# Summing a graph's edges by superblocks of 256 rows in place of blocks of 128

### Which function is being tuned?

```python
xn = layernorm(x)
agg = segment_sum(edge_weight[:, None] * xn[dst], src, 6250)     # the edges
x = x + agg @ W.T + b + linear_attention(xn)                      # 8 heads, elu + 1
x = x + moe(layernorm(x))                                         # top 2 of 8 experts
```

### What was edited?

Edges are ranked and sorted by 25 superblocks of 256 rows. Rounding each superblock's runs up to whole tiles gives 842 tiles in place of 902. A tile's mask, its two scaled masks and its output are twice as wide: six matmuls and an addition of 512 elements a tile, through 3 output buffers of a whole bank in place of 6 of half a bank; the gathered rows have 8 buffers in place of 12. Side work comes in steps of 6 tiles in place of 7, and the weight split every third tile in place of every second. In the ranking, one-hots and placement copies number 25 in place of 49; VectorE takes 16 of the 28 indicators from GpSimd, and the computation of the gains moves from ahead of the counts into the placement loop. The statistics are taken tile by tile, the first 24 tiles ahead of the rest, and 24 of the last 50 sums and squares run inside the sort; x is loaded in 7 pieces.

```diff
+BR = 2 * P
+NB = -(-N // BR)
-RUNS = (E + NG * NT * (RUN - 1)) // RUN
-ETM = (RUNS + NT * (RPT - 1)) // RPT
-UG, HG, OG, BG, LEAD = 12, 8, 4, 6, 6
+RUNS = (E + NG * NB * (RUN - 1)) // RUN
+ETM = (RUNS + NB * (RPT - 1)) // RPT
+UG, RB, HG, OG, BG, LEAD = 12, 8, 6, 5, 3, 5
...
# rank
+    ON_GPSIMD = [g for g in range(NG) if g % 7 in (1, 3, 5)]
+    ON_VECTOR = [g for g in range(NG) if g not in ON_GPSIMD]
+    reach_at = [2 + g * 22 // NG for g in range(NG)]
...
-            v.link(e.tensor_scalar(blk_i, src, 7, None, ALU.logical_shift_right))
+            v.link(e.tensor_scalar(blk_i, src, 8, None, ALU.logical_shift_right))
             v.link(e.tensor_copy(blk16, blk_i))
-            for b in range(NT):
+            for b in range(NB):
                 e.tensor_scalar(onehot[:, b, :], blk16, number[:, b:b + 1], None, ALU.is_equal).then_inc(s_hot, 1)
...
-            for b in range(NT):
+            def indicate(n):
+                k = ON_VECTOR.index(n)
+                if k >= 2:
+                    e.wait_ge(s_dest, ON_VECTOR[k - 2] + 1)
+                e.tensor_scalar(ind_v[k % 2], kio, first_run[:, n:n + 1], None, ALU.is_ge).then_inc(s_ind, 1)
+            e.wait_ge(s_g, 15)
+            for b in range(NB):
                 e.wait_ge(s_pre, b + 1)
                 e.copy_predicated(place, onehot[:, b, :].bitcast(U16), prefix[b % 3][:, 0:EC]).then_inc(s_pos, 1)
-                if b in (1, 42, 45, 46):
-                    moments((1, 42, 45, 46).index(b))
-                if cleared <= b < cleared + 4:
-                    whole(b - cleared)
+                if b in (0, 2, 4):
+                    gains(b // 2)
+                if b in (5, 6, 7, 12):
+                    whole((5, 6, 7, 12).index(b))
+                if b == 18:
+                    moments(0)
+                for n in ON_VECTOR:
+                    if reach_at[n] == b + 1:
+                        indicate(n)
                 e.wait_ge(s_pos, b + 1)
...
+            for k in range(XC // 2 + 1):
+                e.wait_ge(s_x[k], 16)
+                n = range(k * XC, min(k * XC + XC, HALF))
+                for t in n:
+                    total(t)
+                for t in n:
+                    square(t)
+            deviation(0)
...
+            for f, t in rest[:EARLY]:
+                f(t)
...
# graph
-    turns, LOOPS, B0, PACE = ET // UG, ET // (2 * UG), 13, 7
+    turns, LOOPS, B0, PACE, EVERY = -(-ETM // UG), ET // (2 * UG), 13, 6, 3
...
-    out_ps = [c.bank[k // 2][:, k % 2 * D:k % 2 * D + D] for k in range(BG)]
+    out_ps = [c.bank[k] for k in range(BG)]
...
-                e.indirect_dma_start(out=rows[k], out_offset=None, in_=c.z_d,
-                                     in_offset=bass.IndirectOffsetOnAxis(ap=idx[u][:, k:k + 1], axis=0)).then_inc(s_row[k], 16)
+                if n >= RB:
+                    e.wait_ge(s_mm, n - RB + 1)
+                e.indirect_dma_start(out=rows[n % RB], out_offset=None, in_=c.z_d,
+                                     in_offset=bass.IndirectOffsetOnAxis(ap=idx[u][:, k:k + 1], axis=0)).then_inc(s_row[n % RB], 16)
...
-                    rows_of = c.acc[:, bass.ds(starts[t], D)]
+                    rows_of = c.acc[:, bass.ds(starts[t], 2 * D)]
...
-                    if t % 2 == 0:
-                        e.wait_ge(s_mm[k + 1], q + 1)
-                    e.scalar_tensor_tensor(out=rows_of, in0=out_ps[t % BG], scalar=c.gain, in1=rows_of,
-                                           op0=ALU.mult, op1=ALU.add).then_inc(s_add[k], 1)
+                    e.wait_ge(s_mm, tile + 1)
+                    e.scalar_tensor_tensor(out=rows_of, in0=out_ps[tile % BG], scalar=c.gain, in1=rows_of,
+                                           op0=ALU.mult, op1=ALU.add).then_inc(s_add, 1)
...
-                e.matmul(o, w[:, 0, :], rows[k][:, 0:D], start=True, stop=False)
-                e.matmul(o, w[:, 0, :], rows[k][:, D:2 * D], start=False, stop=False)
-                e.matmul(o, w[:, 1, :], rows[k][:, 0:D], start=False, stop=True).then_inc(s_mm[k], 1)
+                w, z = hot[n % HG], rows[n % RB]
+                for half in range(2):
+                    o, at = out_ps[n % BG][:, half * D:half * D + D], slice(half * P, half * P + P)
+                    e.matmul(o, w[:, 0, at], z[:, 0:D], start=True, stop=False)
+                    e.matmul(o, w[:, 0, at], z[:, D:2 * D], start=False, stop=False)
+                    l = e.matmul(o, w[:, 1, at], z[:, 0:D], start=False, stop=True)
+                l.then_inc(s_mm, 1)
```

More of the change, by code:

```diff
@@ L35 @@
 DEN_MIN = 1e-6
-MISC = 3888
+MISC = 3776
 REC = 2440
@@ L115, in build @@
         c.valid = k.take(1)
-        c.column16 = k.take(P, F16)
+        c.column16 = k.take(BR, F16)
         c.gscale, c.gain = k.take(2), k.take(1)
-        c.mean, c.rstd, c.nbias = (k.take(NT) for _ in range(3))
         c.scale = k.take(2)
@@ L143, in build @@
         experts(nc, c, A)
[L146 to L154, removed]
 def rank(nc, c, A):
@@ L162, in rank @@
     rec.t = c.rec[:, :].bitcast(F32)
-    hots = big.take(NT * EC, F16)
-    onehot = matrix(hots, NT, EC)
-    pick1 = matrix(big.take(NT * P, F16), NT, P)
+    hots = big.take(NB * EC, F16)
+    onehot = matrix(hots, NB, EC)
+    pick1 = matrix(big.take(NB * P, F16), NB, P)
     band = big.take(5 * P, F16)
@@ L171, in rank @@
     lo16 = blk16
-    blk_i = big.take(EC, I32)
+    blk_i, low_i, high_i = (big.take(EC, I32) for _ in range(3))
     int1, int2, int3 = (a.bitcast(I32) for a in (mask, upto, base))
-    kio = big.take(SC * P // RUN, F16)
-    ind = [big.take(SC * P // RUN, F16) for _ in range(2)]
+    KR = SC * P // RUN
+    kio = big.take(KR, F16)
+    ind_v, ind_g = ([big.take(KR, F16) for _ in range(2)] for _ in range(2))
     number = big.take(64)
@@ L182, in rank @@
     few = big.take(2, F16)
+    zeros = big.take(P * PC // 2)
+    ones_row = big.take(P)
+    most2, clamp, s_f, both = (big.take(4) for _ in range(4))
+    bits = big.take(2, I32)
+    eps = big.take(2)
+    src, dst, wgt = (big.take(EC, I32) for _ in range(3))
+    pieces = big.take(PC * EC * 2, F16).rearrange("p (k n a) -> p k n a", k=PC, a=2)
+    pairs = pieces.bitcast(I32)[:, :, :, 0]
+    slot_no = matrix(big.take(P * GT, F16), P, GT)
+    col_no = big.take(SC, F16)
+    junk = [matrix(big.take(D), 1, D) for _ in range(4)]
     ring = Arena(c.big, 32768)
@@ L197, in rank @@
     blk_row = rec.take(ET, I32)
[L199 to L208, removed]
     kconst, shifted = misc.take(NG * KG), misc.take(NG * KG)
@@ L212, in rank @@
     what = [misc.take(SC * PC, F16) for _ in range(4)]
-    st = matrix(misc.take(NT * 6), NT, 6)
-    var, std = misc.take(NT), misc.take(NT)
+    less, var, std, rstd, nbias = (misc.take(NT) for _ in range(5))
     wz = matrix(misc.take(DH * D), DH, D)
@@ L228, in rank, with passed, stored @@
     Z = NT // (NG // 4)
[L229 to L236, removed]
+    share = lambda i: range(i // 4 * Z + i % 4 * 2, i // 4 * Z + min(i % 4 * 2 + 2, Z))
+    XC = 7
+    HALF, EARLY = NT // 2, 26
+    def passed(e, sem, m):
         if m >= 2:
-            e.wait_ge(sems[m % 2], 64 * s.j + 16 * (m // 2) if m % 2 == 0 else 48 * s.j + 16 * (m // 2))
-        elif not s.fresh:
-            e.wait_ge(sems[m], 16 * (4 - m) * s.j)
+            e.wait_ge(sem, m - 1)
+    def stored(e, sems, m):
+        if m >= 2:
+            e.wait_ge(sems[m % 2], 16 * (m // 2))
     S = lambda name: c.sem("rank_" + name)
[L244 to L247, removed]
+    s_src, s_load, s_wz, s_blank, s_out, s_spread = map(S, ("src", "load", "wz", "blank", "out", "spread"))
+    s_x = [S(f"x{k}") for k in range(XC)]
+    s_sum, s_sq, s_pick, s_started = map(S, ("sum", "square", "pick", "started"))
+    s_preset, s_x0, s_zero, s_g, s_c, s_k, s_cast = map(S, ("preset", "xzero", "zero", "gpsimd", "vector", "consts", "cast"))
     s_hot, s_cnt, s_runs, s_sta, s_end, s_row, s_blkrow, s_delta, s_diff, s_base = map(S, (
         "hot", "counts", "runs", "starts", "end", "row", "blkrow", "delta", "diff", "base"))
-    s_pre, s_pos, s_ind, s_dest, s_to, s_int, s_piece = map(S, ("prefix", "pos", "ind", "dest", "to", "ints", "pieces"))
-    s_var, s_std, s_norm, s_xn, s_tr, s_xt, s_z, s_zh, s_zo = map(S, ("var", "std", "norm", "xn", "tr", "xt", "z", "zhigh", "zo"))
+    s_pre, s_pos, s_ind, s_indg, s_dest, s_to, s_low, s_int, s_piece = map(S, (
+        "prefix", "pos", "ind", "ind_gpsimd", "dest", "to", "low", "ints", "pieces"))
+    s_std, s_norm, s_xn, s_tr, s_xt, s_z, s_zh, s_zo = map(S, ("std", "norm", "xn", "tr", "xt", "z", "zhigh", "zo"))
     s_max, s_mt, s_mr, s_mb, s_scale, s_whi, s_wlo = map(S, ("max", "most_t", "most_r", "most_b", "scale", "whigh", "wlow"))
@@ L328, in _ @@
             select(differ, c.ident, ALU.not_equal, 1, [[-1, P]], 1, fill=-1.0)
+            iota(kio, [[1, KR]])
             iota(tile_no, [[1, ET]])
             iota(c.column, [[1, P]])
-            iota(kio, [[1, KR]])
+            iota(c.column16, [[1, BR]])
```

(249 more changed lines are left out.)

241 lines of the change are left out of this document (102 added, 139 removed).

### What does the profiler show before the change?

How to read it: one execution, slowest core, us unless ns; L and a number is a source line. 1 busy time by engine, 2 the same in 40 slices (tenths; PEclk the granted TensorE clock), 3 DMA queues, 4 the chain that set the end, 5 groups by cost and what they waited for, 6 DMA issues and landing times. The chain is left out here.

```text
span 2207.3 us, 47772 instructions
## 1 busy us (share of the span) xinstructions
PE 1627.6 (74%) x13448; PEld 1156.6 (52%) x13448; DVE 1431.3 (65%) x3496; ACT 1317.8 (60%) x4250; POOL 1394.6 (63%) x1333
## 2 busy tenths in 40 slices
PE   6786727666666667766666665555499999999998
PEld 3465514444444435545554322223377777777776
DVE  7998826666666666666666677778455555555554
ACT  5464416666666656666666676645565565566564
POOL 2778857777777777777777777764034444444444
PEclk8999858999898788999999755555599999999999
DMA  5022225555555454444443335635123323333222
GB/s 160 1 86 77 73 64 175 150 154 149 151 150 152 144 149 138 123 121 121 122 121 111 105 104 154 194 122 176 31 43 49 48 48 49 46 50 51 46 48 30
DMA packets 139664, 225.37 MB, mean 102 GB/s; under 512 B 33398, under 2 KB 94016, under 8 KB 139298
## 3 DMA queue, kind: packets, MB, share of 16 engines
q0 software_dynamic: 67040, 146.22, 26.8%
q1 hardware_dynamic: 66022, 69.75, 10.2%
q10 hardware_dynamic: 6364, 6.40, 0.9%
HBM read 181.40 MB, written 41.82 MB: 101 GB/s over the span
## 5 line engine op out<-in xcount | busy, mean ns | idle before, releaser
L949 POOL DMA_INDIRECT misc<-z_d,consts x902 | 861.0, 955 | 293.0 <-issue 266.6
L1189 DVE SCALAR_TENSOR_TENSOR acc<-ps,consts,acc 128x256 f32 x902 | 435.1, 482 | 338.5 <-PE ps L1275 327.6
L1781 ACT ACTIVATE misc<-ps,misc 128x128 f32<-128x128 f32 x840 | 239.4, 368 | 239.9 <-PE ps L1746 165.5
L1822 POOL DMA_INDIRECT out<-misc,pos x105 | 166.1, 1582 | 290.1 <-ACT misc L1846 250.6
L974 ACT ACTIVATE rec<-rec,misc 128x128 f16<-128x128 f16 x674 | 229.0, 392 | 198.4 <-DVE rec L1053 197.5
L1273 PE MATMUL ps<-misc 128*128 128x256 f16 x565 | 174.5, 309 | 233.8 <-DMA misc<-z_d,consts 78.2
L1746 PE MATMUL ps<-misc,big 128*128 128x128 f16 x1680 | 328.1, 220 | 0.0
L1744 PE MATMUL ps<-misc,big 128*128 128x128 f16 x1680 | 327.5, 220 | 0.2
L1745 PE MATMUL ps<-misc,big 128*128 128x128 f16 x1680 | 327.1, 220 | 0.0
L974 ACT ACTIVATE misc<-rec,misc 128x128 f16<-128x128 f16 x678 | 230.8, 392 | 152.6 <-DVE rec L1053 151.5
L1761 PE MATMUL ps<-big,rec 128*128 x840 | 320.2, 382 | 0.0
(11 more groups left out here) (335 smaller groups left out, 3750.9 us busy)
## 6 DMA issues: line engine op xcount, KB each, us to landing
big<-in_w2T SPq DMA_DIRECT2D x60, 256.0 KB, 2.9
misc<-z_d,consts POOLq DMA_INDIRECT x902, 2.8
big<-xT_d SPq DMA_DIRECT2D x98, 128.0 KB, 2.7
big<-in_w1T SPq DMA_DIRECT2D x32, 256.0 KB, 3.0
tok_d<-misc SPq DMA_DIRECT2D x50, 132.0 KB, 1.9
xT_d<-misc SPq DMA_DIRECT2D x49, 128.0 KB, 1.7
z_d<-misc SPq DMA_DIRECT2D x49, 128.0 KB, 1.9
acc<-in_x SPq DMA_DIRECT2D x1, 6144.0 KB
```

What stands on the lines that cost most here:

```text
L949: e.indirect_dma_start(out=rows[k], out_offset=None, in_=c.z_d, in_offset=bass.IndirectOffsetOnAxis(ap=idx[u][:, k:k + 1], axis=0)).then_i ...
L1189: e.scalar_tensor_tensor(out=rows_of, in0=out_ps[t % BG], scalar=c.gain, in1=rows_of, op0=ALU.mult, op1=ALU.add).then_inc(s_add[k], 1)
L1781: l = e.activation(hidden[:, m, :], h_ps[u][:, m, :], ACT.Relu, bias=b1x[u][:, m:m + 1])
```

### How fast was the old version?

| | |
|---|---|
| measured time | 2208.92 us (2206.29 to 2210.59) |
| span of the profiled execution | 2207.3 us |
| TensorE, VectorE, ScalarE, GpSimd busy over the span | 1627.6, 1431.3, 1317.8, 1394.6 us |
| edge sum: gathers of GpSimd (L949), idle ahead of them | 902, 861.0 us, 293.0 us |
| VectorE, one-hot masks of the ranking (L383) | 49 of 436 ns |
| GpSimd, run indicators of the ranking (L341) | 28 of 1605 ns |
| ScalarE, sums and squares of the statistics (L534, L536) | 49 of 403 ns and 49 of 495 ns |

### What happened to the run time?

The kernel now needs 4.3% less time.

The changed kernel takes 2114.11 us (2112.02 to 2115.64), the kernel before 2209.05 us: a ratio of 0.9573, 95% interval 0.9559 to 0.9586, or 95 us less. The profiled execution spans 2112.1 us.

A forecast was written before the change was run, and what follows sets the result against it. GpSimd was taken to bound both touched stages, the edge sum at 1.25 us a tile. 2209 less 33 (edge sum) and 40 (before the sort) gave 2136, stated as 2125 us, between 2070 and 2180.

The forecast's parts named there:

- the edge sum: Summing gathered rows per tile: 842 tiles at 1.30 us, 1095 against 1128 us, some 33 us gained, at best 75.
- the work ahead of the sort: Ranking before the sort: fewer placement copies and one-hots, gains moved, against VectorE's added indicators; 40 us net gain.
- its own sum of 2136: Whole kernel: 2209 - 33 - 40 = 2136 us, stated as 2125 because tiles may keep nearer 1.25 us.
- 60 gathers fewer: Edge sum: sixty tiles fewer at 1.25 us give 75 us, if GpSimd stays the slowest.
- its stall: Edge sum: four engines near 1.25 us, with three output buffers, stall and lift the tile to about 1.30 us.
- The single prices: Edge sum, wider tile: addition from 482 to about 748 ns; two scalings of 392 ns widen perhaps 0.1 us each.
- The 24 placement copies: Ranking: 24 copies of 1036 ns go, saving 25 us.
- the 16 indicators: Ranking: VectorE takes 16 indicators, costing some 6 us.
- the one-hots and the gains: Ranking: 24 one-hots go and the gains chain no longer precedes the counts; no separate size given.
- idle time only: Sort: it stays bound by GpSimd's 112 scatters, so statistics moved into it cost only ScalarE idle time.
- The slower side: Edge sum: VectorE, TensorE and ScalarE wait in turn, tile 1.45 us, 94 us more, ending near 2263; slower 0.14.

### Why the forecast came out, and which of its steps did not

The change was forecast to bring the kernel from 2209 to 2125 us, between 2070 and 2180; it took 2114.11 us. Direction, cause and range held; two terms of the sum were off, in opposite directions: the edge sum gave 69 us where 33 were forecast, the work ahead of the sort 25 where 40 were. That the forecast lay within 11 us is thus partly luck, and partly the 11 us that it had taken off its own sum of 2136.

**The main cause: 60 gathers fewer.** GpSimd issues one gather for each tile of 128 edges, 0.95 us and a gap of 0.3 us, and no other engine was busy for as much as 1.25 us in a tile (VectorE came nearest, with 1.11 us in the changed kernel). The 902 gathers took 1134.5 us, the 842 take 1065.2 us: 69 of the 95 us. By count alone it would be 60 x 1.259 = 75.5 us. Two runs show that it is the gathers and not the handshake of the other engines: with one gather for two tiles the changed kernel fell to 2027.45 us and the old one to 1876.38 us. A third shows that the number is what counts: the old kernel with 840 tiles in place of 902 took 2129.79 us. Whether the 1.25 us are GpSimd's issuing or the transfers behind it no run separates; that a gather of 1 KB rows holds GpSimd for 946 ns and a scatter of 64-byte rows for 962 ns speaks for the issuing.

**The wider tile: priced right, its stall not.** The single prices held: the addition of 512 elements was put at 748 ns and took 748 ns, each scaling was to grow by 0.1 us and went from 392 to 498 ns. VectorE was estimated at 1.14 us a tile and was busy 1.11; TensorE was put too high, 1.2 us against 1.06. The step that failed was the one after: that four engines so near to 1.25 us would stall each other to 1.30 us a tile. No stall came: no gap between two gathers is longer than 0.3 us in either trace, and the pitch was 1.267 us. With one gather for two tiles the wide tile took about 1.17 us, so the other engines can keep a pace faster than the gathers'. VectorE's idle time ahead of the addition, 338.5 us before, took up the extra work and still left 87.4 us. So the edge sum gave 69 us where 33 were forecast. What is missing to 75.5 us is gathers that take longer, 962 ns in the mean in place of 955. About half of it lies ahead of the split of the expert weights (1.257 us a tile in place of 1.252, over 637 tiles); the other half comes from the split, where a tile takes 1.30 us in both kernels, but 204 tiles in place of 146.

**The ranking: 25 us, where 40 were forecast.** The 24 placement copies that went gave their 25 us, the 16 indicators cost 6.6 us as expected; what was mis-sized is the rest, 40 - 25 + 6 = 21 us for the one-hots and the gains. The first copy came at 31.9 us in place of 43.6, 11.7 us for the shorter one-hots and the moved gains. The copies' loop then took 42.6 us (from 31.9 to 74.5) in place of 60.3, so 17.7. And 5.0 us went back behind the loop: the first scatter follows the sort's first column mask by 14.6 us, where it took 9.6 (92.8 - 78.2 against 117.7 - 108.1). There the scatter targets are computed behind the first slot mask, and TensorE, which waits for them (6.7 us), starts on the first group 8.3 us behind the column mask in place of 6.0; then ScalarE runs six sums and squares of the moved statistics ahead of the first eviction (the copy of the group's product out of TensorE's output buffer), from 89.0 to 91.7 us, 2.7 us more. So "idle time only" for the moved statistics was not true of the first group. 11.7 + 17.7 + 0.5 (from the loop to the first mask) - 5.0 makes the 24.9 us. What of it a better order would bring is open: with the targets and the slot numbers put back to earlier places, the kernel took 2113.57 us, and the place of the statistics was not tried.

**The slower side did not come.** The forecast's slower side was that the three other engines, waiting on each other in turn, take 1.45 us a tile (842 x 1.45 against 1128 us is 93 us more, where 94 were put down). With half of the gathers the wide tile takes 1.17 us, so even with three output buffers the engines do not hold each other up that far.

### What carries over to other kernels?

Where one engine pays a fixed price per tile, count tiles, the blank ones of a worst-case bound too: widening a tile until the other engines' busy time per tile comes close to that price was nearly free here (the busiest of them went from 0.84 to 1.11 us under 1.25 us, and a tile took 0.007 us longer). Beyond it the width has to be paid for: with half of the gathers the wide tile took 1.17 us and the narrow one 0.89 us. Take the busy time per tile from a window, which is the union of an engine's work, add the price of the wider instruction, and believe the result before adding a stall on top; the idle time that VectorE spent waiting for the engine ahead was room for work here, not a second limit. When work is moved into a stage that another engine bounds, look at the stage's first round: nothing is ahead of it to hide behind.

### What did the runs show of the hardware?

VectorE was held by GpSimd. In the changed kernel GpSimd makes its slot numbers early, beside the one-hots; the timeline of after, GpSimd and the weight load that follows the held one-hot (start, duration; us):

```profile
8.77 4.18 POOL L299 IOTA big<- 128x3584 f16 x2
...
12.93 0.13 PEld L627 LDWEIGHTS ps<-big 128*128 128x128 f16 x2 [3.40 <-DVE big L377]
```

and the one-hots of after and GpSimd's iotas into the same tensor, shortest, median and longest (ns):

```profile
L377 DVE TENSOR_SCALAR big<-big x25: 404/413/3941, 5.4 to 18.1; 128x784 f16<-128x784 f16 x25
...
L299 POOL IOTA big<- x5: 158/323/3901, 2.1 to 12.6; 128x64 f32 x1, 128x28 f32 x1, 128x512 f16 x1, 128x3584 f16 x1
```

One of 25 took 3941 ns where the median is 413, beside the slot numbers' iota of 3901 ns; with that iota moved away the longest was 1050 ns, beside another iota of 1017 ns. The Trainium skill, SBUF — State Buffer, section "SBUF: two separate sides", says that VectorE in its two-port fast modes and GpSimd share a pair of ports under an exclusive lock, and that the one that comes second is blocked for the other's whole instruction; this trace agrees, with 3941 ns beside an iota of 3901 ns.

TensorE's granted clock was higher after. Before, it was 0.83 to 0.93 in the windows from 325 to 1270 us, and 0.52 in the weight split (1270 to 1440 us), where its mean lies near 1.2 of 2.4 GHz; after, with six products a tile, it was 0.99 from 500 to 1100 us, and 1.00 and then 0.95 in the split. One product took 275 ns in place of 321. TensorE was busy 86.13 of 140 us at 1.00 in the split of after, and 134.56 of 200 us at 0.91 before, so its busy time alone does not put these stretches in order. That TensorE's share of the wide tile came out below the estimate fits the higher clock; how much of it the clock makes was not separated.

A gather takes longer in the weight split: 145.97 / 147 = 0.993 us on average of before, where it took 715.00 / 755 = 0.947 us ahead of it. The change keeps it (203.42 / 205 = 0.992 us against 606.60 / 637 = 0.952) and has more tiles in that stretch. What holds them there was not tried.
